# The constant shift of each expert in a fused FFN, attention, FFN kernel: per-share transposes against one broadcast and additions on VectorE

## What was changed

`shift_rows` and its twelve transposes go; the first down product of a bank now starts the accumulation. At unit 12 TensorE transposes the four shift columns once into `prep_ps`, and ScalarE copies them to `shift_all` (128 x 4 x 128). VectorE adds gate times shift to X by itself: four additions of 128x128 at units 18, 19, 21 and 22 (expert 3, tiles 4 to 7), and eight after the row gates of the second FFN, ahead of the residuals of its shares.

```diff
-            def shift_rows(share):
-                _, e, _, n, _ = SHARES[share]
-                pe.wait_ge(gated, share - YBUF + 1 + (share == LAST_SHARE))
-                pe.wait_ge(c_step, 3)
-                for t in range(n // P):
-                    mm(rows_ps(share, t), y_shift[:, e:e + 1].to_broadcast([P, P]), ident[:],
-                       start=(t == 0 or share == LAST_SHARE), stop=False, is_transpose=True)
+            def shift_broadcast():
+                pe.wait_ge(c_step, 3)
+                for e in range(E):
+                    last = mm(prep_ps[:, e * P:(e + 1) * P], y_shift[:, e:e + 1].to_broadcast([P, P]), ident[:],
+                              start=True, stop=True, is_transpose=True)
+                last.then_inc(shift_ps, 1)
+            def rows_bank_free(share):
+                pe.wait_ge(gated, share - YBUF + 1 + (share == LAST_SHARE))
...
                         last = mm(rows_ps(share, t), h_full[:, u % NBUF, i * n + t * P:i * n + (t + 1) * P], w2_raw[:, k, :],
-                                  start=False,
+                                  start=(k % HT == 0 and (t == 0 or share == LAST_SHARE)),
...
                 if count == BACK_FIRST:
                     pe.wait_ge(y_sum_done, ADDS_OF_FIRST)
-                    pe.wait_ge(c_step, 3)
+                    pe.wait_ge(shift_done, 1)
...
+                if u == 12:                     # TensorE, between up(15) and down(12)
+                    shift_broadcast()
...
+                if u == 12:                     # ScalarE, behind gelu(15)
+                    act.wait_ge(shift_ps, 1)
+                    copy(shift_all[:].rearrange("p e d -> p (e d)"), prep_ps[:]).then_inc(shift_done, 1)
...
+            def add_shift(e, tile, row, count):
+                if count == 1:
+                    dve.wait_ge(shift_done, 1)
+                wait(dve, shift_added, count - (OT if tile < OT else NT))
+                xt = X[:, tile, :]
+                ve.scalar_tensor_tensor(out=xt, in0=shift_all[:, e, :], scalar=row_gates[:, row, e:e + 1], in1=xt,
+                                        op0=ALU.mult, op1=ALU.add).then_inc(shift_added, 1)
...
+                dve.wait_ge(shift_added, GT if C == LAST else GT + OT * E)     # residual_by_rows
...
                 if u == 18:
                     last_row_gates()
+                    dve.wait_ge(row_gates_done, 1)
+                if u in (18, 19, 21, 22):       # VectorE, ahead of split(u + 3)
+                    i = (18, 19, 21, 22).index(u)
+                    add_shift(E - 1, NT // 2 + i, i, i + 1)
...
             router_gates(OWN_G)
+            dve.wait_ge(row_gates_done, 2)
+            for e in range(E):
+                for t in range(OT):
+                    add_shift(e, t, t, GT + OT * e + t + 1)
             for share in range(OWN_SHARE, len(SHARES)):
                 residual_by_rows(share)
```

More of the change, by code:

```diff
@@ L150, in build @@
         w_sum_all = sb("w_sum_all", [P, D])
+        shift_all = sb("shift_all", [P, E, D])
         warm = sb("warm", [P, GW], F32R)
@@ L218, in build @@
         gates_zero, gates_T_done = sem("gates_zero"), sem("gates_T_done")
+        shift_ps, shift_done, shift_added = sem("shift_ps"), sem("shift_done"), sem("shift_added")
         gated, y_sum_done = sem("gated"), sem("y_sum_done")
@@ L430, in down @@
                     if first:
-                        shift_rows(share)
+                        rows_bank_free(share)
                     pe.wait_ge(h_gelu, u + 1)
@@ L605, in _ @@
             x_T(OWN_PART + 1)
-            shift_rows(OWN_SHARE)
+            rows_bank_free(OWN_SHARE)
             for u in OWN_FIRST:
```

## The program it belongs to

```python
def ffn(x):                               # E = 4 experts, top 2, D = 128, H = 512
    logits = x @ wr + br
    topk_vals, topk_idx = jax.lax.top_k(logits, 2)
    gates = softmax(topk_vals)
    h = gelu(einsum('nd,edh->enh', x, w1) + b1[:, None, :])
    y = einsum('enh,ehd->end', h, w2) + b2[:, None, :]
    c = einsum('eh,ehd->ed', gelu(b1), w2) + b2
    y_sel, c_sel = take(y, topk_idx), c[topk_idx]
    return einsum('nk,nkd->nd', gates, y_sel - c_sel + c.sum(0))

def attention(x):                         # 1024 keys for each query
    probs = softmax(x @ x.T / sqrt(128))
    mask = probs < 0.01
    vac = where(mask, probs, 0).sum(-1)
    sparse = where(mask, 0, probs); sparse /= sparse.sum(-1) + 1e-9
    return sparse @ x + 0.01 * broadcast(vac) @ W.T

x = x + 0.5 * ffn(layernorm(x))
x = x + attention(layernorm(x))
x = x + 0.5 * ffn(layernorm(x))
```

## The kernel as it stood

| | us |
|---|---|
| device time, median of 3 (lowest) | 93.78 (93.64) |
| profiled execution, its own time | 94.46 |
| its span on the slowest core, 4 | 92.7 |
| spans of all cores | 90.8 to 92.7 |
| TensorE busy, products | 85.4 (92%) |
| VectorE busy | 62.7 (68%) |
| ScalarE busy | 56.6 (61%) |
| GpSimd busy | 22.7 (24%) |
| granted TensorE clock, mean, every core | 1.000 |

### Its profile

How to read it: one execution, slowest core, us unless ns; L and a number is a source line. 1 busy time by engine, 2 the same in 40 slices (tenths; PEclk the granted TensorE clock), 3 DMA queues, 4 the chain that set the end, 5 groups by cost and what they waited for, 6 DMA issues and landing times.

```text
span 92.7 us, 1539 instructions; the slowest of 8 cores (90.8 to 92.7 us)
## 1 busy us (share of the span) xinstructions
PE 85.4 (92%) x497; PEld 71.7 (77%) x497; DVE 62.7 (68%) x207; ACT 56.6 (61%) x122; POOL 22.7 (24%) x34
## 2 busy tenths in 40 slices
PE   3998999959999999999999999979879989999990
PEld 3775898836868788888888989965639969999990
DVE  2465667987989897979886758997189661730241
ACT  0704996564869768686686737029775677875300
POOL 5230441370000097555050406333000220000000
DMA  1989920000850003910000000000000000000001
GB/s 53 219 195 280 318 102 0 0 5 12 209 244 0 0 11 53 336 64 0 0 0 7 0 0 0 0 0 4 0 0 7 0 0 0 0 0 7 0 0 57
DMA packets 2863, 5.05 MB, mean 55 GB/s; under 512 B 680, under 2 KB 1576, under 8 KB 2600
## 3 DMA queue, kind: packets, MB, share of 16 engines
q1 hardware_dynamic: 2136, 4.56, 16.3%
q10 hardware_dynamic: 720, 0.41, 1.9%
HBM read 4.80 MB, written 0.16 MB: 54 GB/s over the span
## 4 chain that ended last, share of the span: by engine, by line
PE 82%; DMA 7%; ACT 3%; issue 2%; DVE 2%; ACTq 1%; DVEq 0%
PE y_ps L417 12%; PE h_ps L382 9%; PE h_ps L385 9%; PE h_ps L379 9%; DMA w_raw<-data 7%; PE y_ps L454 6%; PE y_ps L451 6%; PE y_ps L456 6%; PE y_ps L455 6%; PE h_ps L399 3%; PE h_ps L531 3%; PE y_ps L548 2%; PE prep_ps L548 2%; PE h_ps L538 2%; ACT expS L694 2%
## 5 line engine op out<-in xcount | busy, mean ns | idle before, releaser
L954 DVE TENSOR_TENSOR h_lo<-h_ps,h_hi 128x512 fp32r<-128x512 f32 x22 | 15.1, 687 | 3.4 <-ACT h_ps L643 2.9
L639 ACT ACTIVATE h_hi<-h_ps,b_col 128x512 fp32r<-128x512 f32 x17 | 11.7, 689 | 8.1 <-PE h_ps L385 8.1
L379 PE MATMUL h_ps<-xT_hi,w_hi 128*128 128x512 f32 (+1 forms) x40 | 15.5, 386 | 0.4 <-ACT w_hi L624 0.4
L643 ACT ACTIVATE h_full<-h_ps,b_col 128x256 f32<-128x256 f32 (+1 forms) x28 | 12.2, 493 | 5.2 <-PE h_ps L385 5.2
L643 ACT ACTIVATE h_ps<-h_ps,b_col 128x512 f32<-128x512 f32 x22 | 14.4, 656 | 0.9 <-PE h_ps L385 0.9
L382 PE MATMUL h_ps<-xT_hi,w_lo 128*128 128x512 f32 (+1 forms) x40 | 14.1, 353 | 0.1
L385 PE MATMUL h_ps<-xT_lo,w_hi 128*128 128x512 f32 (+1 forms) x40 | 14.1, 353 | 0.0
L417 PE MATMUL y_ps<-w_raw,h_full 128*128 128x128 f32 x96 | 12.2, 275 | 0.0
L417 PEld LDWEIGHTS y_ps<-w_raw,h_full 128*128 128x128 f32 x96 | 11.4, 192 | 0.0
L454 PE MATMUL y_ps<-h_hi,w_lo 128*128 128x512 f32 x22 | 9.0, 410 | 1.0 <-issue 1.0
L379 PEld LDWEIGHTS h_ps<-xT_hi,w_hi 128*128 128x128 f32 x40 | 7.5, 188 | 2.6 <-ACT w_hi L624 0.6
(11 more groups left out here) (144 smaller groups left out, 159.1 us busy)
## 6 DMA issues: line engine op xcount, KB each, us to landing
gate_all<-gate_dram SPq DMA_DIRECT2D x2, 1024.0 KB, 6.1
w_raw<-data SPq DMA_DIRECT2D x7, 256.0 KB, 8.2
X<-data SPq DMA_DIRECT2D x2, 128.0 KB, 3.1
w_raw<-data ACTq DMA_DIRECT2D x2, 128.0 KB, 4.8
X<-data SPq DMA_DIRECT2D x1, 256.0 KB, 8.4
const_in<-data ACTq DMA_DIRECT2D x1, 70.0 KB, 8.3
y<-X ACTq DMA_DIRECT2D x1, 64.0 KB, 1.6
y<-X SPq DMA_DIRECT2D x1, 64.0 KB, 1.5
```

Of the source, the lines that this page charges most:

```text
L379: mm(ps, hi, hi_x, start=True, stop=False)
L639: nc.scalar.activation(h_hi[:, b, cols], h_ps[:, b, cols], ACT.Gelu, bias=b1_col[:, k:k + 1])
L643: last = nc.scalar.activation(full[:, b, cols], h_ps[:, b, cols], ACT.Gelu, bias=b1_col[:, k:k + 1])
L954: ve.tensor_tensor(h_lo[:, b, :], h_ps[:, b, :], h_hi[:, b, :], ALU.subtract).then_inc(h_lo_done, 1)
```

## Expected

TensorE was taken to bound the kernel before and after. Its net -0.9 us plus 0 to 0.2 lost before the attention gave -0.7, from 93.78 to 93.1 us, range 92.6 to 93.8.

## Timing with the edit

Change in run time: -0.58%.

| | before | after |
|---|---|---|
| device time, median of 22 runs each (lowest), us | 94.17 (93.61) | 93.49 (92.84) |
| ratio after to before, 95% interval | | 0.9942 (0.9921 to 0.9963) |
| profiled execution, its own time, us | 94.46 | 93.98 |
| its span on the slowest core, us | 92.7 (core 4) | 92.2 (core 3) |

The account below looks back on a forecast made before the run.

Parts of the forecast that it names:

- -0.9: TensorE's net over the whole kernel: six pairs of transposes removed give 1.3 us, four transposes added at unit 12 cost 0.4.
- 0 to 0.2: Before the attention: up to 0.2 us of the two pairs saved there may be lost again through VectorE's later chain.
- 0.21 for a pair: TensorE's weight stream: a pair's load begins at 82.62, that of the down products behind it at 82.83, so 0.21 us.
- The four transposes at unit 12: TensorE, first FFN: four transposes added, two pairs' worth, cost 0.4 us.
- ScalarE's copy: Unit 12: a 128x512 copy of about 0.6 us fits, since ScalarE waited 0.16 us and TensorE comes 0.4 us later.
- The step that failed: TensorE's 0.4 us shift VectorE's chain through 2.05 us of normalising, losing up to 0.2 us of two pairs' gain.
- all six pairs in stretches where TensorE has no gap: Two pairs before the attention and four in the last FFN lie where TensorE has no gap; together they give 1.3 us.
- VectorE's twelve additions are free: Four additions of 0.35 us in units 18 to 22 expected to be absorbed; eight in the tail cost nothing.
- the eight at 2.4 us: Tail, VectorE: eight additions after the gates at 81.17 end near 83.6; first residual 1.4 us later, next not due before 85.64.
- The strongest way to slower: Additions in units 18 to 22 delay the h banks; TensorE waits their 1.4 us plus its own 0.4: 94.3 us.

## Looking back

### Why the prediction was nearly right

The forecast was 93.1 us, 0.7 us under 93.78, within 92.6 to 93.8. Measured were 93.49 us against 94.17, or 94.03 without the four longest executions before; the ratio, taken without these four, is 0.9942 (0.9921 to 0.9963), a gain of 0.54 us. The sum was -0.9 and 0 to 0.2, and -0.7 is its weaker end; with the terms unrounded (6 x 0.21 less 0.42) it runs from -0.84 to -0.64.

**The main cause: twelve transposes left TensorE's stream and four came in.** Between two events of one core, the tanh of the second router in the middle of the first FFN and the issue of the last store, the changed kernel takes 59.44 us and the kernel before 60.22, on all cores of a profile the same within 0.07. Three parts make that -0.78 us:

- In the second FFN four pairs are gone, 16.34 to 15.47 us: 0.87, or 0.22 for a pair. The forecast had 0.21 for a pair, read from the distance between the weight loads, and that term held. In a kernel with the transposes simply deleted, and no shift added at all, this stretch was 15.49 us as well, so nothing that replaces them is on the path.
- The four transposes at unit 12 cost 0.42 us, as forecast (0.4): the stretch from that tanh to the first transposition back, in which the sum of the gated expert outputs, `y_sum`, is turned back, grew from 23.03 to 23.45. With them and ScalarE's copy taken out, and all additions left in, it was 23.00. The delay stands in TensorE's stream before the copy starts.
- Two pairs ahead of the attention gave 0.33 us instead of 0.44: the stretch from the first transposition back to that of the normalised tiles shrank from 7.78 to 7.45.

**The step that failed is behind the third.** The forecast took off 0 to 0.2 us there, because TensorE's 0.4 us at unit 12 would shift VectorE's chain through the normalising. It did not happen. The normalising did start later, 57.45 before and 58.15 after, which is 0.42 us counted from the tanh of each profile (30.51 and 30.79). But its tiles were ready 1.7 us ahead of the TensorE load that takes them in the kernel before, and still 1.4 us ahead in the changed one, and in a kernel without the broadcast, where nothing was shifted, the stretch was the same 7.45 us.

What took the gain was a wait for GpSimd. The forecast had all six pairs in stretches where TensorE has no gap, and for one of them that didn't hold. With the pair ahead of it gone, TensorE came to the second transposition back before GpSimd had ended the last addition to `y_sum`, which it reads: its load began 0.12 us after the end of the loads ahead of it, where in the kernel before it began 0.08 us ahead of that end. With that one pair put back, and the two additions that replace it taken out, the stretch was 7.52 us, so that the pair is worth 0.07 us there and not 0.22. The other pair gave its 0.22, and 0.04 came from products ahead of both, for a reason that no run shows. That the 0.11 us lost lie within the forecast's 0 to 0.2 is luck.

**VectorE's twelve additions are free**, as forecast. With all twelve taken out the four stretches stayed as they were, to 0.01 us; with the eight of the tail doubled, 4.30 us in place of 2.19, they stayed as well. The forecast had priced the eight at 2.4 us, from two that take 0.61. In a row each takes 0.27 us, while a single one is recorded with 0.35. The Trainium skill, in "Perfetto Trace Analysis" under "Optimizing Scalar/DVE Operations", says that the recorded latency holds a write acknowledgement that overlaps with the next instruction. The trace agrees that neighbours overlap, 0.35 recorded against 0.27 from start to start; what the overlapping part is it doesn't show. ScalarE's copy, 0.60 us, was free too, as forecast: ScalarE's idle 0.16 us and the 0.42 that TensorE came later made room for it, and the gelu behind it starts 0.42 us later, as TensorE does.

**The strongest way to slower didn't come about.** It was that the additions at units 18 to 22 hold back the banks of the up products, so that TensorE waits. VectorE's slack there did shrink: its wait for ScalarE ahead of a split, 0.71 us at 49.20 before, became 0.41 at 49.91. It didn't vanish, and TensorE had no wait there.

**What stays open** is the difference between 0.78 us in the stretches of each core and the 0.54 us of the times, whose interval ends at 0.74. The time is that of the slowest of eight cores, and in 22 executions of the changed kernel the longest span went from 91.0 to 92.2 us. The profiles place the spread between cores ahead of the tanh of the second router, where the two kernels have the same instructions (it starts at 28.62 to 30.51 us before, at 29.05 to 30.79 after). Whether the change alters that part, or it is chance which core starts late, the runs don't say. The base of the forecast, 93.78 from three runs, was also 0.25 us under the 94.03.

### What to carry to other kernels

On an engine that never waits, price a small operation by the distance from the start of its load to the start of the next one (0.11 us here), not by its recorded length (0.27), and then look, at each place it is taken out, for the wait that ends next: five of six pairs came back in full, 0.22 us each, and the sixth ran into GpSimd's sum and gave 0.07. Work can be given to an engine that waits a microsecond for the bottleneck later in the same stretch; doubling it (4.30 us of additions in place of 2.19, the stretch unchanged) is a quick proof that it is free. Where the metric is the slowest of several cores that come in at different times, compare stretches between two events of the same core.

### What the runs showed of the hardware

- A transposition of 128x128 in float32 is recorded with 272 ns, but a pair costs TensorE's stream 0.22 us, 0.11 each. The Trainium skill, in "TensorE: Matmul & The Clock Gate", Part 4, gives about 275 ns for one of bf16 in a kernel's context; the record agrees, but in a full stream less than half of it is paid.
- On the second chip, where the kernels with parts left out or doubled were timed, the granted clock of cores 0 to 3 fell to 0.81 after TensorE had been busy without a break at 1.00. Windows view of core 2 of the kernel with doubled additions (stretch, length, busy us and instructions of each engine, clock, DMA share, GB/s):

```profile
25.00:40.00 15.00, 15.00 (x72) 12.30 (x71) 12.75 (x34) 11.92 (x22) 6.44 (x5) 1.00 0.20 72
41.00:55.00 14.00, 14.00 (x63) 12.02 (x62) 10.44 (x20) 9.20 (x16) 3.85 (x3) 0.81 0.00 1
56.00:62.00 6.00, 5.85 (x49) 5.47 (x48) 5.40 (x20) 1.79 (x5) 2.28 (x3) 1.00 0.00 0
```

  and of core 5 in the same execution:

```profile
41.00:55.00 14.00, 13.96 (x72) 11.59 (x71) 11.58 (x25) 9.41 (x17) 3.89 (x3) 1.00 0.01 1
```

  Core 2 took 24.73 us for the stretch from the tanh to the first transposition back, a core at 1.000 took 23.45: 1.3 us more, over twice the gain of this change. Core 5 was as busy and kept its clock, so that busy time alone doesn't tell which core slows down; why cores 0 to 3 do, the runs don't show. The shortest run of the kernel before was 94.67 us on that chip, against 93.61 on the first.
